# One of four heads of the state-key product moved from VectorE to GpSimd, with new instruction orders, in a delta-rule phase

### What does this kernel compute?

```python
k = k / jnp.maximum(jnp.linalg.norm(k, axis=-1, keepdims=True), NORM_EPS)
S0 = jnp.zeros((b, NH, D, D), x.dtype)

def step(S, inp):
    q_t, k_t, v_t, beta_t = inp
    retrieval = jnp.einsum('bhij,bhj->bhi', S, k_t)
    S = S + jnp.einsum('bhi,bhj->bhij', beta_t * (v_t - retrieval), k_t)
    o_t = jnp.einsum('bhij,bhj->bhi', S, q_t)
    return (S, o_t)
_, out_t = lax.scan(step, S0, (q, k, v, beta))
scan_out = out_t.transpose(1, 0, 2, 3).reshape(b, t, NH * D)
return x + scan_out @ w_out + b_out
```

### What does the change do?

GpSimd multiplies the last head (of four) of the state by the key for every step but the first of a chunk, and VectorE the other three; at the first step of a chunk VectorE still does all four. VectorE makes a copy of the normalised keys of the last head in SBUF (`klast`) once in a chunk, for GpSimd to read. VectorE's reduction waits for both products. The orders of the stages in the bodies of GpSimd, TensorE, ScalarE and VectorE are new; those of TensorE and ScalarE are cut here to their beginnings.

```diff
--- before.py
+++ after.py
@@ -1495,6 +1495,7 @@
         O = [sb(f"o{p}", [128, CH, HD]) for p in range(2)]
         ksq, bab, bneg = (sb(n, [128, CH, HD]) for n in ("ksq", "bab", "bneg"))
         ss, inv = sb("ss", [128, CH * HH]), sb("inv", [128, CH * HH])
+        klast = sb("klast", [128, CH, DH])
         S, ou = (sb(n, [128, HD * DH]) for n in ("state", "outer"))
         mk = [sb(f"mk{n}", [128, HD, DH + 1]) for n in range(2)]
         mq = [sb(f"mq{n}", [128, HD * DH]) for n in range(2)]
@@ -1540,7 +1541,7 @@
         s_ost, s_otl = sem("o_stored"), sem("o_in")
         s_ott, s_ote, s_wo, s_woe = sem("ot_done"), sem("ot_evac"), sem("wout_done"), sem("wout_evac")
         s_h3, s_st3, s_rs3, s_ddn, s_dtt, s_dte = (sem(n) for n in ("h3_ready", "stats3", "rstd3", "d_ready", "dt_done", "dt_evac"))
-        s_ia = sem("k_inv_chain")
+        s_ia, s_kp, s_kl = sem("k_inv_chain"), sem("last_head_products"), sem("last_head_keys")
         s_su1, s_mn1, s_sv1, s_su3, s_mn3, s_sv3 = (sem(n) for n in (
             "sums1", "means1", "squares1", "sums3", "means3", "squares3"))
         s_lg, s_lge, s_ls, s_ex, s_wm = sem("logits"), sem("logits_evac"), sem("logits_less_max"), sem("exps"), sem("expert_weights")
@@ -1731,6 +1732,19 @@
                 V.tensor_tensor(shift3[:], rs3[:], mean3[:], ALU.mult).then_inc(s_nd, 1)
 
             @stage
+            def times_k(c, t):
+                if t < steps_of(c):
+                    if t == 1:
+                        pool.wait_ge(s_kl, c.of(1, 1))
+                        pool.sem_inc(s_turn, 1)
+                    wait(pool, s_rk, c.of(CH, t - 1))
+                    pool.sem_inc(s_turn, 1)
+                    pool.wait_ge(s_st, c.of(CH, t))
+                    pool.sem_inc(s_turn, 1)
+                    V.tensor_tensor(mk[t % 2][:, HD - DH:, 0:DH], S[:, (HD - DH) * DH:].rearrange("p (i j) -> p i j", j=DH),
+                                    klast[:, t, :].unsqueeze(1).broadcast_to([128, DH, DH]), ALU.mult).then_inc(s_kp, 1)
+
+            @stage
             def times_q(c, t):
                 if t < steps_of(c):
                     wait(pool, s_fold, c.of(CH, t - 1))
@@ -1768,35 +1782,46 @@
                 V.tensor_tensor(bab[:], bab[:], bneg[:], ALU.add).then_inc(s_bl, 1)
 
             def body(n2, n1, c, p, r):
+                times_k(c, 1)
                 times_q(c, 0)
                 halves(c, 0)
+                times_k(c, 2)
                 times_q(c, 1)
                 halves(c, 1)
+                times_k(c, 3)
                 times_q(c, 2)
                 halves(c, 2)
+                times_k(c, 4)
                 times_q(c, 3)
                 halves(c, 3)
+                times_k(c, 5)
                 times_q(c, 4)
                 add_base(p)
+                times_k(c, 6)
                 halves(c, 4)
                 times_q(c, 5)
                 halves(c, 5)
                 means3(p)
+                times_k(c, 7)
                 times_q(c, 6)
                 halves(c, 6)
+                times_k(c, 8)
                 times_q(c, 7)
+                rstd3(p)
                 halves(c, 7)
-                rstd3(p)
+                times_k(c, 9)
                 times_q(c, 8)
+                halves(c, 8)
+                times_k(c, 10)
+                times_q(c, 9)
+                halves(c, 9)
                 means1(n2)
-                halves(c, 8)
-                times_q(c, 9)
+                times_k(c, 11)
+                times_q(c, 10)
                 beta_sum(n1)
-                halves(c, 9)
-                times_q(c, 10)
                 halves(c, 10)
+                times_q(c, 11)
                 rstd1(n2)
-                times_q(c, 11)
                 halves(c, 11)
 
             schedule(pool, body)
@@ -1937,47 +1962,47 @@
                 turn_norm(n1, 0)
                 turn_norm(n1, 1)
                 project(n1, 0)
+                turn_o(p, 0)
                 turn_norm(n1, 2)
-                turn_o(p, 0)
                 project(n1, 1)
                 project_out(p, 0)
...
@@ -2159,81 +2184,81 @@
                     V.activation(mk[t % 2][:, :, DH:DH + 1], D[c.par][:, t, 2 * HD:3 * HD].unsqueeze(2), ACT.Copy, scale=-1.0).then_inc(s_vin, 1)
 
             def body(n2, n1, c, p, r):
+                norm_row(n1, 0)
                 value(c, 2)
-                exps(r)
-                norm_row(n1, 0)
                 norm_row(n1, 1)
                 reduced(p, 2)
                 normed(n1, 0)
-                norm_row(n1, 2)
...
@@ -2288,8 +2313,17 @@
                     dve.wait_ge(s_beta, c.of(1, 1))
                     l_step.start(c)
                 if t < steps_of(c):
+                    n = HH if t == 0 else HH - 1
+                    l_step.mark(V.tensor_tensor(mk[t % 2][:, 0:n * DH, 0:DH].rearrange("p (h i) j -> p h i j", h=n),
+                                                heads(S[:])[:, 0:n], along_i(kn[:, t, :])[:, 0:n], ALU.mult))
+
+            @stage
+            def correct(c, t):
+                if t < steps_of(c):
                     k, b = kn[:, t, :], D[c.par][:, t, 3 * HD:4 * HD]
-                    l_step.then(V.tensor_tensor(mk[t % 2][:, :, 0:DH].rearrange("p (h i) j -> p h i j", h=HH), heads(S[:]), along_i(k), ALU.mult))
+                    l_step.wait()
+                    if t > 0:
+                        dve.wait_ge(s_kp, c.of(CH - 1, t))
                     dve.wait_ge(s_vin, c.of(CH, t + 1))
                     V.tensor_reduce(rk, mk[t % 2][:], AX.X, ALU.add).then_inc(s_rk, 1)
                     dve.wait_ge(s_rk, c.of(CH, t + 1))
@@ -2297,6 +2331,11 @@
                     l_step.then(V.tensor_tensor(heads(ou[:]), u[:].rearrange("p (h i) -> p h i", h=HH).unsqueeze(3).broadcast_to([128, HH, DH, DH]),
                                                 along_i(k), ALU.mult))
 
+            def last_head(k):
+
+                kk = D[k.par][:, :, HD + (HH - 1) * DH:2 * HD]
+                V.tensor_tensor(klast[:], kk, invp.rearrange("p (t h) -> p t h", h=HH)[:, :, HH - 1:HH].broadcast_to([128, CH, DH]), ALU.mult).then_inc(s_kl, 1)
+
             @stage
             def update(c, t):
                 if t < steps_of(c):
@@ -2315,6 +2354,7 @@
             def keys_end(k):
                 dve.wait_ge(s_inv, k.of(1, 1))
                 l_kb.then(V.tensor_copy(invp, inv[:]))
+                last_head(k)
                 kk = D[k.par][:, :, HD:2 * HD].rearrange("p t (h j) -> p t h j", h=HH)
                 V.tensor_tensor(kn.rearrange("p t (h j) -> p t h j", h=HH), kk, invp.rearrange("p (t h) -> p t h", h=HH).unsqueeze(3).broadcast_to([128, CH, HH, DH]), ALU.mult).then_inc(s_kn, 1)
                 l_kb.end()
@@ -2348,31 +2388,43 @@
                 if n1 is not None and n1.it is None and n1.off == 0:
                     split_bias()
                 retrieve(c, 0)
+                correct(c, 0)
                 update(c, 0)
+                retrieve(c, 1)
+                correct(c, 1)
+                update(c, 1)
                 router_a(r)
-                retrieve(c, 1)
-                update(c, 1)
+                retrieve(c, 2)
+                correct(c, 2)
                 router_b(r)
-                retrieve(c, 2)
                 update(c, 2)
                 retrieve(c, 3)
+                correct(c, 3)
                 update(c, 3)
                 retrieve(c, 4)
+                correct(c, 4)
                 update(c, 4)
                 retrieve(c, 5)
+                correct(c, 5)
                 update(c, 5)
                 retrieve(c, 6)
+                correct(c, 6)
                 update(c, 6)
                 retrieve(c, 7)
+                correct(c, 7)
                 update(c, 7)
+                retrieve(c, 8)
+                correct(c, 8)
+                update(c, 8)
                 keys_sums(n1)
-                retrieve(c, 8)
-                update(c, 8)
                 retrieve(c, 9)
+                correct(c, 9)
                 update(c, 9)
                 retrieve(c, 10)
+                correct(c, 10)
                 update(c, 10)
                 retrieve(c, 11)
+                correct(c, 11)
                 update(c, 11)
                 keys_end(n1)
 
```

More of the change, by code:

```diff
@@ L1947, in body @@
                 turn_o(p, 2)
+                turn_weights(r)
                 turn_pair(r, 0, 0)
-                turn_weights(r)
                 project_out(p, 2)
@@ L1953, in body @@
                 multiply_pair(r, 0, 0)
+                turn_pair(r, 0, 3)
                 multiply_pair(r, 0, 1)
-                turn_pair(r, 0, 3)
+                turn_pair(r, 1, 0)
                 multiply_pair(r, 0, 2)
-                turn_pair(r, 1, 0)
+                turn_pair(r, 1, 1)
                 multiply_pair(r, 0, 3)
-                turn_pair(r, 1, 1)
+                turn_pair(r, 1, 2)
                 reduce(c, 0)
-                turn_pair(r, 1, 2)
+                turn_pair(r, 1, 3)
                 multiply_pair(r, 1, 0)
```

(71 more changed lines are left out.)

### Where does the old version spend its time?

How to read it: one execution, slowest core, us unless ns; L and a number is a source line. 1 busy time by engine, 2 the same in 40 slices (tenths; PEclk the granted TensorE clock), 3 DMA queues, 4 the chain that set the end, 5 groups by cost and what they waited for, 6 DMA issues and landing times. The chain is left out here.

```text
span 2415.3 us, 27799 instructions
## 1 busy us (share of the span) xinstructions
PE 1971.9 (82%) x8174; PEld 1350.3 (56%) x8174; DVE 1637.3 (68%) x2144; ACT 1211.9 (50%) x2669; POOL 894.1 (37%) x625
## 2 busy tenths in 40 slices
PE   5799999999971299999934349988898888998788
PEld 3466666666640276776611226655665556766666
DVE  2788888888825632220013999999899998999900
ACT  1578787787840022222113236556566555666443
POOL 0000000000000123223222777777777777877710
PEclk8899999999985599999967679999999999999889
DMA  4000000000002022223122122321222212222000
GB/s 142 7 13 26 22 16 25 12 25 12 24 21 78 11 58 70 58 70 91 23 83 76 41 66 75 79 72 49 50 70 76 79 52 60 52 74 70 20 20 10
DMA packets 103623, 119.40 MB, mean 49 GB/s; under 512 B 34903, under 2 KB 93351, under 8 KB 101210
## 3 DMA queue, kind: packets, MB, share of 16 engines
q1 hardware_dynamic: 86534, 101.93, 14.6%
q0 software_dynamic: 11520, 10.85, 2.7%
q10 hardware_dynamic: 5460, 5.41, 0.8%
HBM read 68.60 MB, written 49.52 MB: 49 GB/s over the span
## 5 line engine op out<-in xcount | busy, mean ns | idle before, releaser
L1740 POOL TENSOR_TENSOR d_mq<-d_state,d_qkvb 128x1024 f32<-128x1024 f32 x165 | 389.4, 2360 | 190.5 <-DVE d_state L2304 188.3
L1917 PE MATMUL d_py<-d_wex,d_xt 128*128 128x256 f32 x1344 | 325.9, 386 | 4.1 <-ACT d_xt L2132 4.1
L1917 PEld LDWEIGHTS d_py<-d_wex,d_xt 128*128 128x128 f32 x1344 | 244.0, 191 | 49.8 <-issue 12.0
L1752 POOL TENSOR_TENSOR d_fold<-d_mq 128x512 f32<-128x512 f32 x165 | 236.4, 1433 | 22.7 <-POOL d_mq L1740 22.7
L2304 DVE TENSOR_TENSOR d_state<-d_state,d_outer 128x1024 f32<-128x1024 f32 x165 | 226.0, 1370 | 14.7 <-POOL d_mq L1740 8.9
L343 POOL COPY h<-imgs 128x148 f32 (+1 forms) x16 | 6.3, 398 | 601.8 <-DVE xh L909 584.9
L1930 PE MATMUL d_po<-d_fold,d_ident 128*128 128x256 f32 x672 | 172.4, 415 | 68.1 <-POOL d_fold L1752 68.1
L2294 DVE TENSOR_REDUCE d_pk<-d_mk 128x64 f32<-128x1088 f32 x165 | 213.6, 1295 | 14.1
L2292 DVE TENSOR_TENSOR d_mk<-d_state,d_pk 128x1024 f32<-128x1024 f32 x165 | 201.1, 1219 | 11.1 <-issue 6.8
L2297 DVE TENSOR_TENSOR d_outer<-d_u,d_pk 128x1024 f32<-128x1024 f32 x165 | 201.4, 1221 | 6.4 <-DVE d_u L2296 0.9
L1930 PEld LDWEIGHTS d_po<-d_fold,d_ident 128*128 128x128 f32 x672 | 138.7, 211 | 94.3 <-issue 39.4
(11 more groups left out here) (289 smaller groups left out, 3763.1 us busy)
## 6 DMA issues: line engine op xcount, KB each, us to landing
proj_rows<-d_pr SPq DMA_DIRECT2D x42, 512.0 KB, 2.6
d_qkvb<-proj_rows SPq DMA_DIRECT2D x56, 384.0 KB, 6.9
e_w<-in_w SPq DMA_DIRECT2D x8, 1028.0 KB
e_w<-in_w SPq DMA_DIRECT2D x8, 1024.0 KB
d_h<-acc_rows SPq DMA_DIRECT2D x42, 128.0 KB
o_rows<-d_o SPq DMA_DIRECT2D x56, 96.0 KB, 2.1
d_otm<-o_rows SPq DMA_DIRECT2D x42, 128.0 KB, 2.1
out_dram<-d_outb ACTq DMA_DIRECT2D x41, 128.0 KB
```

Of the source, the lines that this page charges most:

```text
L1740: V.tensor_tensor(heads(mq[t % 2][:]), heads(S[:]), along_i(D[c.par][:, t, 0:HD]), ALU.mult).then_inc(s_mq, 1)
L1752: V.tensor_tensor(out, x[:, :, 0:DH // 2], x[:, :, DH // 2:], ALU.add).then_inc(s_fold, 1)
L1917: last = V.matmul(py[:, 0:C], xt[q % 2][:, n // CT, c, :], wex[:, c, e * C:(e + 1) * C], start=False, stop=q == NQ - 1 and n == 2 * CT - 1)
```

### How long did it take before?

| | value |
|---|---|
| time, median of 3 | 2416.6 us (2414.93 to 2422.36) |
| profiled execution's own time | 2417.1 us |
| its span | 2415.3 us |
| PE busy in the span | 1971.9 us, 82% |
| DVE busy | 1637.3 us, 68% |
| ACT busy | 1211.9 us, 50% |
| POOL busy | 894.1 us, 37% |
| largest share of the chain that ended last | DVE 29% |
| DVE's share of time, slices 25 to 38 of 40 | nine tenths or so, PE beside it eight to nine |

### Did it help?

The kernel now needs 2.8% more time.

The changed kernel takes 2485.2 us (median of 4, 2484.24 to 2486.98) against 2416.3 us before: a ratio of 1.0275, with a 95% interval of 1.0257 to 1.0293. It is 69 us slower; the span of the profiled execution grew by 67 us, from 2415.3 to 2482.4 us.

A forecast was written before the change was run, and what follows sets the result against it. VectorE was taken to set the pace in the delta phase. Product saving, stretched updates, keys and side-job delays summed to -46 + 48 + 4 + 25 = +31 us, giving 2447 us, between 2385 and 2500 us.

The forecast's parts named there:

- The saving: VectorE's product of state and key in the delta phase: a quarter less, about 0.30 us in 151 to 154 steps, some 46 us.
- The fold against the update: GpSimd's fold overlaps VectorE's next update by 0.6 us, stretching it 0.45 us in each of 154 steps: 48 us more.
- The keys: Preparing the last head's keys on VectorE: 0.3 us in each of 14 chunks, 4 us.
- The late product: GpSimd's side jobs delay VectorE through the last head's late key product: 1.8 us a chunk, 25 us.
- a way to a faster kernel: New order clears the fold from the update, side jobs fall into idle time: about 2385 us; chance of faster 0.34.

### Why was the prediction right in direction and too small?

**The cause.** The split makes the kernel slower because GpSimd's chain no longer fits into VectorE's step. After an update GpSimd now makes the last head's product, the query product and the fold, and in an ordinary step is through 4.69 us later, while VectorE wants its next update at 4.05 us. VectorE meets this in two ways, and together they cost more than the shorter product saves: the update runs into the fold and is stretched, and the reduction waits for GpSimd's product where GpSimd is late. With the split alone, in the old orders, the kernel took 2478.6 us (a ratio of 1.0257); with the new orders alone 2449.3 us; with both 2485.2 us, against 2416.3 us before. The profile's account of the 67 us by which the span grew: -40.2 us of product, +4.9 us for the keys, +37.5 us of longer updates, +65.1 us of idle time before the reduction, which waits for GpSimd's part of the product and for ScalarE's column of -v.

**The saving: mechanism right, a little less than forecast.** Three heads in place of four were forecast to save 46 us; they took 952 ns against 1219, and saved 40.2 us.

**The fold against the update: the mechanism right, the size in part by luck.** GpSimd's fold was forecast to move into the update, overlap it by 0.6 us and stretch it by 0.45 us in each of 154 steps; with 21 us there already that made 48 us more. In ordinary steps it was so: the update overlapped the fold by 0.64 us and took 1.73 us instead of 1.22. (The forecast read 4.41 us from one update's end to the next one's start off a single step; in the ordinary step before it is 4.22 us. Less 0.27 us for the shorter product, plus 0.09 us for a reduction that starts later, that is 4.04 us, and 4.1 had been forecast.) But of the 165 updates only 95 were stretched, and by 0.64 us on average, most of them by 0.6 us or more; the updates' busy time grew by 37.5 us (mean 1370 to 1597 ns). Fewer collisions and harder ones came out near the forecast. With half of the fold left out the changed kernel took 2419.2 us, 66 us less, and the kernel before 2396.3 us, only 22 us less: 44 us of what half a fold costs, in stretched updates and later products together, come with the change. With half a fold in both, the change still costs 23 us.

**The keys: right.** 4 us were forecast, without a row to take it from; 4.9 us were measured (14 times 353 ns).

**The late product: the term that failed.** The prediction gave all the waiting before the reduction 25 us, as 1.8 us a chunk of delay by GpSimd's side jobs, about one addition of 1.9 us. Measured were 65 us, from two sources. First, the wait for GpSimd's product itself was 42.0 us, 3 us a chunk: 34 waits of 1.2 us on average, at three places of a chunk. A side job between two products delays not one thing but two, the last head's product and the query product behind it; a side job that starts with an update is itself held, 2.5 to 2.9 us for an addition that takes 1.8 us unhindered; and the delay moves the next fold behind the start of an update, which holds it for another 1.0 us (2.29 us instead of 1.27), so that the next product is late again. Where VectorE kept the whole product in the three late steps of each chunk, this wait fell to 0.3 us and the kernel took 2460.3 us, 25 us less than the changed one. Second, there were 21.4 us of waiting for ScalarE's column of -v, which the new order puts behind evacuations that wait for TensorE. The prediction looked at the new orders only as a way to a faster kernel and never asked what they delay. In the kernel with the new orders and without the split this wait was 35.8 us, as much as its loss of 31 us; no run took it away there. In the changed kernel it lies partly over the other waits: with the column moved forward its wait fell by 12 us and the time to 2480.3 us, which is not clearly different.

**The sum.** -46 + 48 + 4 + 25 = +31 us was forecast, -40 + 37.5 + 5 + 65 = +67 us is what the trace shows. The predicted 2447 us is 38 us short. The last term is 40 us too small; the saving 6 us too large and the stretching 10 us too large nearly cancel each other. The measured 2485 us lies near the upper end of the range given.

**A small term left out.** In an ordinary step the reduction starts 0.21 us after VectorE's own product instead of 0.12 us, in some 64 steps: about 6 us of the saving go back so. They are part of the 65 us.

**What stays open.** The 42.0 and 21.4 us are shares by what came last; taking one away uncovers others, as two runs show, so they aren't separate prices. The new orders' share in the loss of the changed kernel lies between nothing and some 13 us (the intervals of the two timings with the split overlap), and why they hurt the unsplit kernel more than the split one was not tried. TensorE's granted clock is a rival that no run isolates: from 1350 to 1500 us its mean was 0.80 of full speed before and 0.72 in the changed kernel, from 1500 to 1700 us 0.97 and 0.94. With the split alone it was as low (0.74 and 0.95), and there VectorE waited 0.4 us for ScalarE's column, so the clock by itself does not make that wait.

### What carries over to other kernels?

Before work goes from the pacing engine to a helper, add up the helper's chain from the moment that the data is ready to the moment that the pacing engine may collide with it: here 0.19 + 0.7 + 2.36 + 0.18 + 1.27 = 4.7 us against an update wanted at 4.05 us, so that an ordinary step went from 5.45 to 5.75 us although the product got shorter. Whichever of the two began later lost the overlap but for 0.15 us. The helper's irregular jobs, which its slack had paid for in the main, become waits of the pacing engine as soon as it hands something back in every step. And a new order has to be read for each small instruction that the pacing engine waits for, not only for the large ones.

### What did the runs show of the hardware?

- An update of VectorE with both inputs in SBUF (128x1024, 1.22 us alone) that began while GpSimd was at an elementwise instruction on 512 or more elements took longer by the rest of that instruction less 0.14 to 0.16 us, in all 95 stretched updates of the changed kernel and, with 0.14 to 0.15 us, in all 38 of the kernel before: 0.50 us of overlap made it 1.57 us, 0.80 us made it 1.88, 1.27 us made it 2.35. A GpSimd instruction on 3 numbers (L1729), under way at 13 updates with 0.39 to 0.72 us left, did not stretch them (1.22 or 1.23 us).
- Where the update began first, GpSimd's instruction was held: a fold took 2.25 to 2.29 us instead of 1.27. Small work on GpSimd is held as well: an instruction on 3 numbers (L1691, a product with a constant) took 1.21 us each of the 12 times that it began beside an update, and a like one (L1699) 0.23 us without. The page "SBUF — State Buffer" of the Trainium skill, section "Who interferes with whom", calls the ports that the two engines share "an exclusive lock"; the 1.21 us agree, as 1.11 us of the update were left each time.
- GpSimd's product of 256 elements took 729 ns, half a fold (256 elements) 731 ns where nothing held it, a whole one 1.27 us, and the 1024-element product 2.36 us: roughly 0.2 us fixed and 0.21 us for each 100 elements (2.36 - 0.73 over 768 elements).
- A reduction that waits for GpSimd's semaphore too started 0.21 us after its own engine's product instead of 0.12 us, in 64 steps in which GpSimd's product was done 0.07 to 0.48 us before VectorE's. In the kernel where VectorE kept the whole product in three more steps of a chunk, the reductions of those steps had no such wait and mostly started after 0.12 us, those of the split steps mostly after 0.21 us.
